# A graph-attention and expert block on one core: the experts' output bias through TensorE, their outputs kept by ScalarE

## Chip, core and metric

The kernel runs on one core of a Trainium2 chip. The metric is the device time of one execution in microseconds (us), and less is better. The engines are TensorE (PE, with its weight loads as PEld), VectorE (DVE), ScalarE (ACT), GpSimd (POOL) and SyncE (SP). A "q" behind a name (DVEq) means the engine's sequencer, which fetches, waits and dispatches. The granted clock is TensorE's, with 1.00 for 2.4 GHz and 0.50 for 1.2 GHz.

## What is computed

The block takes 3125 nodes of 256 features and 50000 edges. Two graph-attention layers come first. Then a gate, itself a small graph attention over the same edges, scores four experts for each node, and the two best are mixed:

```python
x = x + gnn(layernorm(x), edges)              # two attention layers
y = layernorm(x)
h = (y @ W_gat).reshape(N, 4, 4)              # gate: 4 heads, 4 experts
e = leaky_relu(a_src[src] + a_dst[dst])       # softmax over the edges into a node
scores = layernorm(agg + b_gat).reshape(N, 4, 4).mean(1)
w = softmax(top2(scores))
for ei in range(4):
    hh = gelu(y @ W1[ei] + b1[ei])            # 256 -> 512
    out += gate[ei] * (hh @ W2[ei] + b2[ei])  # 512 -> 256
x = x + out
```

The change concerns the last product, `hh @ W2[ei] + b2[ei]`, which the kernel computes for every node and every expert, before the gate is known.

## The kernel before, in words

The nodes are cut into 25 tiles of 125. The edges are sorted by their destination's tile and stand in 304 columns of 128 for the gate, four columns to a group, so 76 groups. After the two attention layers comes one long stage in which two things run side by side.

**The experts.** There are 100 units, one for each tile and expert; unit `m` is tile `m // 4` and expert `m % 4`. For a unit TensorE makes `hidden(m)` (L773, eight fp32 products of 125 columns, which show as 16 records, since an fp32 product is two passes), ScalarE's `gelu(m)` (L553) takes it through four Gelu activations into SBUF, TensorE's `back(m)` (L782) makes four fp32 products of 256 columns, eight records, into bank `4 + m % 4`, and VectorE's `keep_expert(m)` (L1193) adds the bias `b2` and writes the sum to `ob` in SBUF. SyncE spills `ob` to DRAM tile by tile (L367) and counts `freed` up. TensorE's order is `hidden(m + 2)`, `back(m)`, `hidden(m + 3)`, `back(m + 1)`, and so on. `back(m)` waits for `gelu(m)` and for `keep_expert(m - 4)`; `gelu(m)` waits for `hidden(m)` and `back(m - 4)`.

**The gate's minima.** GpSimd fetches the source rows of one column at a time with an indirect DMA (L416). ScalarE makes four masks a group (L561, `masks(g)`), in a ring of four groups: `masks(g)` waits until VectorE has finished group `g - 4`. VectorE's `lower(g)` loads two tile numbers of the group into registers (L1197, a TENSOR_LOAD in DVEq), waits for masks and rows, and for each of the four columns subtracts (L1207, into one of two buffers `apart`) and takes the minimum into `best` (L1214).

The order of the two kinds of work on ScalarE and VectorE is written down by `groups_before(m, lag, first)`, with two due times in us, `FETCHED = 5.02` for a group and `MADE = 4.05` for a unit. On ScalarE it puts each group's masks before some unit's gelu, for instance `masks(74)` before `gelu(93)` and `masks(75)` before `gelu(95)`; on VectorE it puts one or two calls of `keep_expert` between two groups.

When all minima are there, VectorE makes two one-hot blocks (L1228, `gate_S`), TensorE transposes `best` (L806), VectorE reduces the 25 tiles (L1236), and the rest of the gate and the final mixture follow, one after the other.

Of the kernel before, what the change touches and what calls it, by code (L numbers as in the profile page):

```python
# [14 lines left out]
def graph_block_kernel(nc, x, src, dst, W_P_w, W_P_b, W_pos, q1, k1, v1, ln1_s, ln1_b,  # L15
# [4 lines left out]
    ALU = mybir.AluOpType  # L20
# [4 lines left out]
    N, DM = x.shape  # L25
    NP, NT = 125, 25
# [20 lines left out]
    NX, HG = 4, 4  # L47
# [6 lines left out]
    RING = 4  # L54
    FAR = float(2 ** 50)
    FF = W1.shape[2]
    FC = FF // 128
# [4 lines left out]
    NG2 = T2 // G  # L62
    UNITS = NT * NX
# [11 lines left out]
    with ctx:  # L75
        def sb(name, shape, dt=f32):
            return ctx.enter_context(nc.sbuf_tensor(name, shape, dt))

        def sem(name):
            return ctx.enter_context(nc.semaphore(name))  # L80
# [15 lines left out]
        ones = sb("ones", [128, 128])  # L96
# [11 lines left out]
        w2_sb = region_a[:, 2 * NX * FF:2 * NX * FF + NQ * DM].rearrange("p (c n) -> p c n", n=DM)  # L108
# [10 lines left out]
        def parts(region, *sizes):  # L119

            at = 0
            for n in sizes:
                yield region[:, at:at + n]
                at += n
# [91 lines left out]
        t16, t16b, t4, b2_sb, ob, score, rank, e4, gate, t1, t1b = parts(  # L216
            region_k[:, :], NT * NF, NT * NF, NT * NX, NX * DM, 2 * NX * DM, NT * NX, NT * NX, NT * NX, NT * NX, NT, NT)
        of_chunks = ob
        b2_sb = b2_sb[0:NP, :].rearrange("p (e n) -> p e n", e=NX)
        ob = ob[0:NP, :].rearrange("p (r e n) -> p r e n", r=2, e=NX)  # L220
        hid = region_v[:, 0:RING * FC * NP].rearrange("p (r f n) -> p r f n", r=RING, f=FC)
        t16, t16b, score, rank, t4, e4, gate, t1, t1b = (
# [26 lines left out]
        bank = lambda i: PS[:, i, :]  # L249
# [6 lines left out]
        s_lists, s_x, s_w, s_w12 = sem("s_lists"), sem("s_x"), sem("s_w"), sem("s_w12")  # L256
# [17 lines left out]
        MS = {k: sem(f"s_m{k}") for k in ("hid", "gelu", "out", "evac", "spill", "freed", "acc", "own")}  # L274
# [33 lines left out]
        def groups_before(m, lag, first):  # L308

            after, until = (MADE * (k + lag) if 0 <= k < UNITS else (-1e9, 1e9)[k > 0] for k in (m - 1, m))  # L310
            return [g for g in range(NG2) if after <= due(g) - first < until]
# [7 lines left out]
        def _(sp):  # L319
# [28 lines left out]
            for e in range(NX):  # L348
                for k in range(2):
                    sp.dma_start(w1_sb[:, k, e * FF:(e + 1) * FF], W1[e, k * 128:(k + 1) * 128, :]).then_inc(s_w12, 16)  # L350
                sp.dma_start(w2_sb[:, e * FC:(e + 1) * FC, :], W2[e, :, :].rearrange("(c p) n -> p c n", p=128)).then_inc(s_w12, 16)
            sp.dma_start(b2_sb.rearrange("p e n -> p (e n)"), b2.rearrange("e n -> (e n)")[None, :].broadcast_to([NP, NX * DM])).then_inc(s_w12, 16)

            for c in range(NCH):

# [66 lines left out]
        def _(act):  # L422
# [71 lines left out]
            with act.Fori(0, J1 // (RD * U)) as it:  # L494
                for r in range(RD):
# [3 lines left out]
                    for u in range(U):  # L499
                        last = nc.scalar.activation(hot_part[0:P1, par, u, :], at_lane[0:P1, par, :, u], ACT.Copy,  # L500
                                                    scale=part_of[0][:, ds((it * RD + r) * U + u, 1)])
# [16 lines left out]
            for l in range(2):  # L518
                node_stage(l)
                meet(act, 1 + 2 * l)  # L520
                e = ES[l]
# [8 lines left out]
                with act.Fori(0, IT1) as it:  # L530
                    for r in range(R1):
                        g = it * R1 + r
# [13 lines left out]
            def gelu(m):  # L546

                ex = m % NX
                act.wait_ge(MS["hid"], m + 1)
                if m >= RING:  # L550
                    act.wait_ge(MS["out"], m - RING + 1)
                for f in range(FC):
                    last = nc.scalar.activation(hid[:, m % RING, f, :], bank(m % RING)[:, f * NP:(f + 1) * NP], ACT.Gelu, bias=b1c[:, ex * FC + f:ex * FC + f + 1])  # L553
                last.then_inc(MS["gelu"], 1)

            def masks(g):

                if g >= RING:
                    act.wait_ge(GS["own"], (g - RING + 1) * G)
                for j in range(G):  # L560
                    last = nc.scalar.activation(mask[:, g % RING, j, :], iota_n[:, :], ACT.Square, bias=far[:, g * G + j:g * G + j + 1], scale=FAR)  # L561
                last.then_inc(GS["mask"], 1)

            act.wait_ge(GS["far"], 1)
            for m in range(UNITS):
                for g in groups_before(m, 1, FETCHED * 2):
                    masks(g)
                gelu(m)
            for g in groups_before(UNITS, 1, FETCHED * 2):
                masks(g)  # L570

# [32 lines left out]
        def _(pe):  # L604
# [124 lines left out]
            for l in range(2):  # L729
                node_stage(l)  # L730
                meet(pe, 1 + 2 * l)
                e = ES[l]
# [16 lines left out]
                with pe.Fori(0, IT1) as it:  # L749
                    for r in range(R1):  # L750
                        g = it * R1 + r
# [25 lines left out]
            def back(m, ex):  # L777

                pe.wait_ge(MS["evac"], m + 1)
                pe.wait_ge(MS["gelu"], m + 1 + RING)  # L780
                for f in range(FC):
                    last = nc.tensor.matmul(bank(RING + ex)[0:NP, 0:DM], hid[:, ex, f, :], w2_sb[:, ex * FC + f, :], start=(f == 0), stop=(f == FC - 1))  # L782
                last.then_inc(MS["out"], 1)

            AHEAD = 2
# [2 lines left out]
            with pe.Fori(0, NT - 1) as t:  # L788
                for ex in range(NX):
                    to = ex + AHEAD  # L790
                    hidden(t * NX + to, t + to // NX, to % NX)
                    back(t * NX + ex, ex)
            for ex in range(NX):
                m = (NT - 1) * NX + ex
                if m + AHEAD < UNITS:
                    hidden(m + AHEAD, NT - 1, ex + AHEAD)
                back(m, ex)
# [4 lines left out]
            for t in range(NT):  # L802
                if t >= 8:
                    pe.wait_ge(GS["red"], t - 7)
                for h in range(HG):
                    last = nc.tensor.transpose(bank(t % 8)[0:NP, h * 128:(h + 1) * 128], best[:, t, h, :], ident[:, :])  # L806
# [48 lines left out]
        def _(dve):  # L855
            v = nc.vector
# [32 lines left out]
            def hot_tiles(i, to, step, u):  # L889
                P, T = (P1, P2)[i], (T1, T2)[i]  # L890
                return v.tensor_scalar(to, iota_t[0:P, 0:T], tcol[i][:, ds(step * U + u, 1)], None, ALU.is_equal)
# [75 lines left out]
            with dve.Fori(0, J1 // (RD * U)) as it:  # L967
                for r in range(RD):
# [8 lines left out]
                    for u in range(U // 2, U):  # L977
                        last = hot_tiles(0, hotT[0:P1, par, u, 0:T1], step, u)
# [119 lines left out]
            for l in range(2):  # L1098
# [9 lines left out]
                e = ES[l]  # L1108
# [10 lines left out]
                with dve.Fori(0, IT1) as it:  # L1119
                    for r in range(R1):  # L1120
                        g, par, rb = it * R1 + r, r % 2, r % RB1
# [62 lines left out]
            own.did(v.memset(best[:, :, :, :], BIG))  # L1184
            own.wait()

            def keep_expert(m):

                ex, t = m % NX, m // NX
                if ex == 0 and t >= 2:  # L1190
                    dve.wait_ge(MS["freed"], t - 1)
                dve.wait_ge(MS["out"], m + 1)
                v.tensor_tensor(ob[:, t % 2, ex, :], bank(RING + ex)[0:NP, 0:DM], b2_sb[:, ex, :], ALU.add).then_inc(MS["evac"], 1)  # L1193

            def lower(g):

                at = nc.values_load_multi_w_load_instructions(  # L1197
                    tmap[1][0:1, g * GP:(g + 1) * GP], engines=[v.engine], min_val=0, max_val=NT - 1,
                    skip_runtime_bounds_check_because="it counts up to 24 comparisons")[1]
                dve.wait_ge(GS["mask"], g + 1)  # L1200
                dve.wait_ge(s_rows[g % RING], (g // RING + 1) * 16 * G)
                for j in range(G + 1):
                    n = g * G + j
                    if j < G:
                        if n >= 2:
                            dve.wait_ge(GS["own"], n - 1)
                        v.tensor_tensor(apart[:, n % 2, :, :], mask[:, g % RING, j, :][:, None, :].broadcast_to([128, HG, NP]),  # L1207
                                        GAT[:, n, NF:DG][:, :, None].broadcast_to([128, HG, NP]), ALU.subtract).then_inc(GS["apart"], 1)
                    if j > 0:
                        m = best[:, ds(at[(j - 1) // 2], 1), :, :].rearrange("p a h n -> p (a h) n")  # L1210
                        dve.wait_ge(GS["apart"], n)
                        if n >= 2:
                            dve.wait_ge(GS["own"], n - 1)
                        v.tensor_tensor(m, apart[:, (n - 1) % 2, :, :], m, ALU.min).then_inc(GS["own"], 1)  # L1214

            dve.wait_ge(s_w12, 16 * (3 * NX + 1))
            for m in range(UNITS):
                for g in groups_before(m, 3, 0):
                    lower(g)
                keep_expert(m)  # L1220
            for g in groups_before(UNITS, 3, 0):
                lower(g)


            def gate_S(c):
                if c >= 4:
                    dve.wait_ge(GS["agg"], c - 3)
                v.tensor_tensor(Sg[c % 4], lane4[:, None, :, :].broadcast_to([128, CW // CB, 128, CB]),  # L1228
                                loc16[:, c * CW:(c + 1) * CW].rearrange("p (b j) -> p b j", j=CB)[:, :, None, :].broadcast_to([128, CW // CB, 128, CB]),
                                ALU.is_equal).then_inc(GS["S"], 1)  # L1230

            gate_S(0)
            gate_S(1)
            for t in range(NT):
# [19 lines left out]
            for i in range(1, NPART):  # L1254
# [3 lines left out]
                last = v.tensor_copy(adm16[0:NP, :, i, :], rest)  # L1258
# [71 lines left out]
            t, tb = t16[:, :, :], t16b[:, :, :]  # L1330
# [95 lines left out]
```

## Time and profile before

| | us |
|---|---|
| median of 3 runs | 2387.29 (2384.87 to 2389.35) |
| the profiled execution | 2386.86 |
| its span, first to last instruction | 2385.0 |

| engine | busy us in the span | share |
|---|---|---|
| PE | 1634.6 | 69% |
| DVE | 1686.7 | 71% |
| ACT | 930.9 | 39% |
| POOL | 1198.1 | 50% |

The shares are means over stages with different limits. The stage with the experts and the minima runs from about 1743 to 2187 us of the span, and only there does the change add or remove instructions, but for the size of one DMA before it.

### The profile page before, as it was taken

What the parts mean: (1) busy time and instruction counts of PE and PEld (TensorE: products, weight loads), DVE (VectorE), ACT (ScalarE), POOL (GpSimd) and SP (SyncE); (2) the same over time, 40 slices, a digit from 0 to 9 for tenths busy, and PEclk for the clock granted to TensorE, in tenths of its full rate; (3) what the DMA queues carried; (4) which work ended last, traced back from release to release, by engine and by line L of the source; (5) the groups of instructions that cost most, each with busy time, mean ns of one, the idle gap of its engine ahead of it and who ended that gap; (6) DMA issues with size and microseconds to landing.
All of it is one profiled execution on the core that took longest, in us unless ns stands there. A gap on an engine that the chain in (4) does not pass through costs nothing. (4 is left out here: it accounts for less than half of the span.)

```text
span 2385.0 us, 38729 instructions
## 1 busy us (share of the span) xinstructions
PE 1634.6 (69%) x10610; PEld 1368.9 (57%) x10611; DVE 1686.7 (71%) x3616; ACT 930.9 (39%) x2621; POOL 1198.1 (50%) x1190
## 2 busy tenths in 40 slices
PE   0699375777777776456777767763798888887660
PEld 0355154666666666246666666652597777776550
DVE  8999737666666665735555555546579999999768
ACT  0799243444444444232223222221254444442330
POOL 0000005777777777047777777770057777771000
PEclk9999687999999999679888888876589999999555
DMA  3000012333333336233333333364111111114404
GB/s 86 1 0 0 0 36 83 100 101 101 100 101 101 101 102 84 26 94 100 105 102 105 101 104 99 103 84 105 43 21 40 34 37 39 34 36 98 120 18 123
DMA packets 70362, 170.89 MB, mean 72 GB/s; under 512 B 22401, under 2 KB 31987, under 8 KB 70046
## 3 DMA queue, kind: packets, MB, share of 16 engines
q0 software_dynamic: 51968, 118.53, 20.5%
q1 hardware_dynamic: 17558, 48.46, 7.2%
q10 hardware_dynamic: 770, 3.20, 0.4%
q14 instruction: 47, 0.39, 0.1%
q8 instruction: 19, 0.31, 0.1%
HBM read 144.26 MB, written 25.85 MB: 71 GB/s over the span
## 5 line engine op out<-in xcount | busy, mean ns | idle before, releaser
L402 POOL DMA_INDIRECT region_k<-kv_tab,idx x880 | 879.7, 1000 | 726.7 <-SPq L283 459.3
L1139 DVE TENSOR_TENSOR region_a<-PS,region_k 128x512 f32<-128x512 f32 x220 | 152.2, 692 | 451.1 <-DMA region_k<-kv_tab,idx 423.3
L416 POOL DMA_INDIRECT region_c<-gate_tab,idx x304 | 317.6, 1045 | 232.9 <-DMA gate_tab<-hn 140.5
L712 PE MATMUL PS<-region_v,region_x 128*125 128x136 f32 x1760 | 335.3, 322 | 4.7 <-DVE region_v L1152 4.7
L702 PE MATMUL PS<-ident,region_x 128*125 128x128 bf16 x896 | 106.7, 246 | 314.5 <-DVE region_x L1111 313.4
L430 ACT COPY region_x<-PS 125x136 f32 x440 | 119.8, 272 | 472.4 <-PE PS L715 472.4
L712 PEld LDWEIGHTS PS<-region_v,region_x 128*125 128x125 f32 x1760 | 292.5, 228 | 6.2 <-DVE region_v L1152 6.1
L738 PE MATMUL PS<-region_c,region_v 125*128 x1776 | 289.1, 314 | 0.5 <-ACT region_v L525 0.5
L702 PEld LDWEIGHTS PS<-ident,region_x 128*125 128x125 bf16 x896 | 77.3, 148 | 360.9 <-DVE region_x L1111 349.5
L738 PEld LDWEIGHTS PS<-region_c,region_v 125*128 125x128 f32 x1776 | 252.8, 219 | 0.8 <-issue 0.8
L782 PE MATMUL PS<-region_a,region_v 128*125 128x256 f32 x800 | 198.0, 391 | 72.8 <-ACT region_v L553 38.3
L715 PE MATMUL PS<-region_x,ident 125*125 x880 | 217.3, 333 | 16.3 <-ACT region_x L430 2.0
L1214 DVE TENSOR_TENSOR region_x<-apart,region_x 128x500 f32 x304 | 205.3, 675 | 7.9
L1207 DVE TENSOR_TENSOR apart<-mask,region_c 128x500 f32<-128x500 bf16 x304 | 199.1, 676 | 5.5 <-ACT mask L561 0.2
L782 PEld LDWEIGHTS PS<-region_a,region_v 128*125 128x125 f32 x800 | 143.6, 189 | 100.5 <-ACT region_v L553 46.6
L773 PEld LDWEIGHTS PS<-region_b,region_a 128*128 128x128 f32 x1600 | 196.5, 194 | 6.0 <-ACTq L283 0.6
L773 PE MATMUL PS<-region_b,region_a 128*128 (+1 forms) x1600 | 196.7, 277 | 0.6 <-ACTq L544 0.6
L525 ACT CAST region_v<-PS 125x512 f32<-125x512 bf16 x224 | 129.5, 578 | 152.7 <-PE PS L702 152.2
L715 PEld LDWEIGHTS PS<-region_x,ident 125*125 125x125 f32 x880 | 156.3, 220 | 49.5 <-issue 49.1
L561 ACT ACTIVATE mask<-iota,far 128x125 bf16<-128x125 f32 x304 | 96.5, 391 | 215.3 <-DVE region_x L1214 215.3
L634 PE MATMUL PS<-region_b,region_k 125*128 125x440 f16 x400 | 143.8, 360 | 41.7 <-ACT region_k L500 41.6
L500 ACT ACTIVATE region_k<-region_k,region_c 125x128 f16<-125x128 f16 x400 | 168.0, 526 | 0.9 <-DVE region_k L887 0.9
(228 smaller groups left out, 2615.8 us busy)
## 6 DMA issues: line engine op xcount, KB each, us to landing
region_k<-kv_tab,idx POOLq DMA_INDIRECT x880
expert_tab<-region_k SPq DMA_DIRECT2D x25, 448.0 KB
region_a<-expert_tab SPq DMA_DIRECT2D x13, 448.0 KB
kv_tab<-region_b SPq DMA_DIRECT2D x10, 560.0 KB
region_c<-gate_tab,idx POOLq DMA_INDIRECT x304
region_x<-in_x SPq DMA_DIRECT2D x1, 2800.0 KB
x_tab<-region_x SPq DMA_DIRECT2D x5, 560.0 KB
region_x<-x_tab SPq DMA_DIRECT2D x1, 2800.0 KB
```

What stands on the lines that cost most here:

```text
L402: nc.gpsimd.indirect_dma_start(out=kv[:, g % RB1, j, :], out_offset=None, in_=kv_tab, in_offset=bass.IndirectOffsetOnAxis(ap=idx[0][:, g * ...
L416: nc.gpsimd.indirect_dma_start(out=GAT[:, c, :], out_offset=None, in_=gate_tab, in_offset=bass.IndirectOffsetOnAxis(ap=idx[1][:, c:c + 1], ...
L500: last = nc.scalar.activation(hot_part[0:P1, par, u, :], at_lane[0:P1, par, :, u], ACT.Copy, scale=part_of[0][:, ds((it * RD + r) * U + u, ...
L702: last = nc.tensor.transpose(bank16(par)[0:S_.shape[2], j * 128:(j + 1) * 128], S_[:, j, :], ident16[:, :])
L712: nc.tensor.matmul(bank(4 + u)[0:stationary.shape[2], 0:width], stationary[:, j, :], part, start=(j == 2 * u and i == 0), stop=False)
L715: nc.tensor.matmul(b, ident[0:NP, 0:NP], flat(sums[:, ds(at[u], 1), :]), start=False, stop=True).then_inc(e["agg"], 1)
L738: last = nc.tensor.matmul(bank(2 + par)[:, j * 128:(j + 1) * 128], ST[:, par, j, :], flat(Q[:, ds(at[j // 2], 1), :]), start=True, stop=True)
L773: last = nc.tensor.matmul(bank(ex)[:, f * NP:(f + 1) * NP], w1_sb[:, a, q * 128:(q + 1) * 128], yT[:, a, ds(t * NP, NP)], start=(a == 0), ...
L782: last = nc.tensor.matmul(bank(RING + ex)[0:NP, 0:DM], hid[:, ex, f, :], w2_sb[:, ex * FC + f, :], start=(f == 0), stop=(f == FC - 1))
L1139: o.did(v.tensor_tensor(prod[:, :, :], bank(2 + par).rearrange("p (j d) -> p j d", j=G), kv[:, rb, :, 0:D], ALU.mult))
L1207: v.tensor_tensor(apart[:, n % 2, :, :], mask[:, g % RING, j, :][:, None, :].broadcast_to([128, HG, NP]), GAT[:, n, NF:DG][:, :, None].bro ...
L1214: v.tensor_tensor(m, apart[:, (n - 1) % 2, :, :], m, ALU.min).then_inc(GS["own"], 1)
```

## The change

The bias is no longer added behind the product. `b2` now lies in one row of SBUF instead of 125 copies, and `back(m)` begins with a one-row product, a row of ones times the expert's row of `b2`, into which the four products are then accumulated. `keep_expert` moves from VectorE to ScalarE and is a plain copy out of PSUM; it stands behind `gelu(m)` for unit `m - 2`, and the last two stand behind the loop. VectorE's loop over the groups has nothing between the groups any more. Since the one-hot blocks of `gate_S` share memory with the hidden values, VectorE now waits for the last `back` before the first `gate_S`. The table of due times is not touched.

```diff
-        b2_sb = b2_sb[0:NP, :].rearrange("p (e n) -> p e n", e=NX)
+        b2_sb = b2_sb[0:1, :].rearrange("p (e n) -> p e n", e=NX)
...
-            sp.dma_start(b2_sb.rearrange("p e n -> p (e n)"), b2.rearrange("e n -> (e n)")[None, :].broadcast_to([NP, NX * DM])).then_inc(s_w12, 16)
+            sp.dma_start(b2_sb.rearrange("p e n -> p (e n)"), b2.rearrange("e n -> (e n)")[None, :]).then_inc(s_w12, 16)
...
+            def keep_expert(m):
+
+                ex, t = m % NX, m // NX
+                if ex == 0 and t >= 2:
+                    act.wait_ge(MS["freed"], t - 1)
+                act.wait_ge(MS["out"], m + 1)
+                nc.scalar.copy(ob[:, t % 2, ex, :], bank(RING + ex)[0:NP, 0:DM]).then_inc(MS["evac"], 1)
+
...
                 gelu(m)
+                if m >= 2:
+                    keep_expert(m - 2)
+            for m in range(UNITS - 2, UNITS):
+                keep_expert(m)
...
                 pe.wait_ge(MS["gelu"], m + 1 + RING)
+                nc.tensor.matmul(bank(RING + ex)[0:NP, 0:DM], ones[0:1, 0:NP], b2_sb[:, ex, :], start=True, stop=False)
                 for f in range(FC):
-                    last = nc.tensor.matmul(bank(RING + ex)[0:NP, 0:DM], hid[:, ex, f, :], w2_sb[:, ex * FC + f, :], start=(f == 0), stop=(f == FC - 1))
+                    last = nc.tensor.matmul(bank(RING + ex)[0:NP, 0:DM], hid[:, ex, f, :], w2_sb[:, ex * FC + f, :], start=False, stop=(f == FC - 1))
...
-            def keep_expert(m):
-
-                ex, t = m % NX, m // NX
-                if ex == 0 and t >= 2:
-                    dve.wait_ge(MS["freed"], t - 1)
-                dve.wait_ge(MS["out"], m + 1)
-                v.tensor_tensor(ob[:, t % 2, ex, :], bank(RING + ex)[0:NP, 0:DM], b2_sb[:, ex, :], ALU.add).then_inc(MS["evac"], 1)
-
...
-            dve.wait_ge(s_w12, 16 * (3 * NX + 1))
-            for m in range(UNITS):
-                for g in groups_before(m, 3, 0):
-                    lower(g)
-                keep_expert(m)
-            for g in groups_before(UNITS, 3, 0):
+            for g in range(NG2):
                 lower(g)
...
+            dve.wait_ge(MS["out"], UNITS)
             gate_S(0)
```

On VectorE, the boundary between two groups in the middle of the stage, before: the last two minima of a group, the kept expert, the load of the next group's tile numbers, the next subtractions (`s_gown` counts minima, `s_gapart` subtractions, `s_mout` the products of `back`).

```order
L1214 ISA [waits s_gown,s_gapart]
L1214 TENSOR_TENSOR region_x<-apart,region_x 128x500
L1214 TENSOR_TENSOR region_x<-apart,region_x 128x500 [waits s_gown,s_gapart]
L1193 TENSOR_TENSOR region_k<-PS,region_k 125x256 [waits s_mout]
L1197 TENSOR_LOAD tmap
L1207 TENSOR_TENSOR apart<-mask,region_c 128x500 [waits s_gown,s_rows2,s_gmask]
L1207 TENSOR_TENSOR apart<-mask,region_c 128x500 [waits s_gown]
```

The same place now, where the lines have moved down by five:

```order
L1219 ISA [waits s_gown,s_gapart]
L1219 TENSOR_TENSOR region_x<-apart,region_x 128x500
L1219 TENSOR_TENSOR region_x<-apart,region_x 128x500 [waits s_gown,s_gapart]
L1202 TENSOR_LOAD tmap
L1212 TENSOR_TENSOR apart<-mask,region_c 128x500 [waits s_gown,s_rows2,s_gmask]
L1212 TENSOR_TENSOR apart<-mask,region_c 128x500 [waits s_gown]
```

The addition between the groups is gone; the load of the tile numbers and the three waits behind it stand as they did.

On ScalarE in the middle of the stage, before: the masks of a group and the activations of the units between them.

```order
L561 ACTIVATE mask<-iota,far 128x125 [waits s_gown]
L561 ACTIVATE mask<-iota,far 128x125 x3
L553 ACTIVATE region_v<-PS,b1c 128x125 [waits s_mout,s_mhid]
L553 ACTIVATE region_v<-PS,b1c 128x125 x3
L553 ACTIVATE region_v<-PS,b1c 128x125 [waits s_mout,s_mhid]
L553 ACTIVATE region_v<-PS,b1c 128x125 x3
L561 ACTIVATE mask<-iota,far 128x125 [waits s_gown]
L561 ACTIVATE mask<-iota,far 128x125 x3
```

The same kind of place now:

```order
L569 ACTIVATE mask<-iota,far 128x125 [waits s_gown]
L569 ACTIVATE mask<-iota,far 128x125 x3
L553 ACTIVATE region_v<-PS,b1c 128x125 [waits s_mout,s_mhid]
L553 ACTIVATE region_v<-PS,b1c 128x125 x3
L562 COPY region_k<-PS 125x256 [waits s_mout]
L553 ACTIVATE region_v<-PS,b1c 128x125 [waits s_mout,s_mhid]
L553 ACTIVATE region_v<-PS,b1c 128x125 x3
L562 COPY region_k<-PS 125x256 [waits s_mout]
L569 ACTIVATE mask<-iota,far 128x125 [waits s_gown]
L569 ACTIVATE mask<-iota,far 128x125 x3
```

A copy that waits for a `back` stands behind each unit's activations; the masks keep their places among the units.

## Rows read from the trace of the kernel before

**Rows 1.** The page's chain that ended last: shares of the span by line.

```profile
DVE region_x L1214 8%; DVE apart L1207 3%; DVE region_x L1397 2%; ACT region_x L577 1%; PE PS L658 1%; PE PS L836 1%; PE PS L828 1%; PE PS L815 1%; PE PS L673 1%; DVE region_k L1193 1%; DVE mx L1236 1%; PE PS L649 1%; DVEq L1197 1%; DVE st L992 0%; DVE region_x L1184 0%
```

**Rows 2.** Busy time by stretch: stretch, length, PE, PEld, DVE, ACT, POOL (instructions), granted clock, DMA.

```profile
1800.00:1850.00 50.00, 41.06 (x269) 37.12 (x267) 48.45 (x84) 22.44 (x81) 38.72 (x38) 1.00 0.19 39
```

**Rows 3.** Waits from 1745 to 2190: who, for whom, us in total, times, longest.

```profile
ACT mask L561 <- DVE region_x L1214: 215.3, 71, 3.6
```

**Rows 4.** Timeline of VectorE at the stage's start: start, us, line, operation, tiles, count.

```profile
1758.69 0.76 DVE L1193 TENSOR_TENSOR region_k<-PS,region_k 125x256 f32<-125x256 f32 x2
1759.61 1.33 DVE L1207 TENSOR_TENSOR apart<-mask,region_c 128x500 f32<-128x500 bf16 x2 [0.15 <-ACT mask L561]
...
1765.17 1.26 DVE L1207 TENSOR_TENSOR apart<-mask,region_c 128x500 f32<-128x500 bf16 x2
...
1770.32 0.75 DVE L1193 TENSOR_TENSOR region_k<-PS,region_k 125x256 f32<-125x256 f32 x2
1770.99 1.26 DVE L1207 TENSOR_TENSOR apart<-mask,region_c 128x500 f32<-128x500 bf16 x2
...
1776.48 1.26 DVE L1207 TENSOR_TENSOR apart<-mask,region_c 128x500 f32<-128x500 bf16 x2
```

**Rows 5.** Timeline of VectorE at the stage's end.

```profile
2177.88 1.26 DVE L1207 TENSOR_TENSOR apart<-mask,region_c 128x500 f32<-128x500 bf16 x2
...
2181.67 1.46 DVE L1214 TENSOR_TENSOR region_x<-apart,region_x 128x500 f32 x2
...
2187.01 0.42 DVE L1193 TENSOR_TENSOR region_k<-PS,region_k 125x256 f32<-125x256 f32 x1 [2.56 <-PE PS L782]
2187.35 2.35 DVE L1228 TENSOR_TENSOR region_v<-lane,loc 128x2048 bf16<-128x2048 bf16 x2
```

**Rows 6.** Chain that ended last, in order of time, 1880.5 to 1883: start, us, what.

```profile
1881.41 0.06 DVE region_x L1214
...
1881.54 0.52 DVEq L1197
1882.06 0.10 DVE region_k L1193
...
1882.28 0.02 DVEq L1213
...
1882.34 0.67 DVE apart L1207
```

**Rows 7.** Timeline of TensorE from 1750: one unit's back, hidden, the next back.

```profile
1750.02 1.89 PE L782 MATMUL PS<-region_a,region_v 128*125 128x256 f32 x8
1751.75 1.95 PE L773 MATMUL PS<-region_b,region_a 128*128 x16
1753.53 1.89 PE L782 MATMUL PS<-region_a,region_v 128*125 128x256 f32 x8
```

**Rows 8.** Line L782: records, ns shortest/median/longest, first and last start.

```profile
L782 PE MATMUL PS<-region_a,region_v x800: 378/380/791, 1750.0 to 2186.6; 128*125 128x256 f32 x160
```

**Rows 9.** Timeline of TensorE from 36: fp32 products over 125, 25 and 24 rows.

```profile
37.60 0.62 PE L613 MATMUL PS<-cnt,before 125*125 125x25 f32 x2
38.15 0.61 PE L614 MATMUL PS<-before,tiles_b 25*125 25x25 f32 x2
39.45 0.89 PE L617 MATMUL PS<-region_c,ones 24*1 24x220 f32 x2 [0.69 <-DVE region_c L939]
```

**Rows 10.** Line L463: ScalarE's copy of 256 columns out of PSUM, in ns.

```profile
L463 ACT COPY region_b<-PS x50: 372/378/381, 313.2 to 1033.7; 125x256 f32 x40, 125x256 f32<-125x256 f32 x10
```

**Rows 11.** Timeline of ScalarE: a group's masks, a unit's gelu.

```profile
1776.27 1.27 ACT L561 ACTIVATE mask<-iota,far 128x125 bf16<-128x125 f32 x4 [3.55 <-DVE region_x L1214]
1777.44 1.10 ACT L553 ACTIVATE region_v<-PS,b1c 128x125 f32<-128x125 f32 x4
```

**Rows 12.** Line L416: the row fetches, ns, first and last start.

```profile
L416 POOL DMA_INDIRECT region_c<-gate_tab,idx x304: 940/997/1455, 1748.4 to 2157.4; - x152
```

**Rows 13.** Waits of SyncE's queue from 1740: the spills until they land.

```profile
SPq L369 <- DMA expert_tab<-region_k: 63.3, 25, 3.0
```

## The prediction, made before the run

> **What bounds the kernel now.** I read the page's chain first, then busy time by stretch, then the waits and the timelines of the stage with the experts. In the chain the largest lines of the whole program are VectorE's minimum and subtraction, L1214 and L1207 [rows 1]. In a stretch of that stage VectorE is busy 48.45 of 50 us, TensorE 41.06 at a granted clock of 1.00, ScalarE 22.44 [rows 2]. ScalarE's masks waited 215.3 us for VectorE's minima [rows 3]: all others are paced by VectorE. So the stage ends when VectorE has done its 76 groups and kept the last experts, and what VectorE loses or gains there the end sees.
>
> VectorE's own pace: from the first subtraction of one group to that of the next it is 5.82 us where two experts are kept between (1765.17 to 1770.99) and 5.49 where one is (1770.99 to 1776.48) [rows 4]. So a second kept expert costs 0.33 us. The first subtractions of groups 0 and 75 start at 1759.61 and 2177.88, 418.27 us apart over 75 steps [rows 4, 5]; 75 x 5.49 is 411.75, and the other 6.5 are second experts in 18 of the steps (18 x 0.33 = 5.9) and a few slow ones.
>
> **What leaving out the kept experts gives VectorE.** The tempting sum is 100 x 0.33 = 33 us. The chain speaks against it for the first expert of each step. At a boundary with one kept expert, the last minimum starts at 1881.41, the sequencer's load of the next tile numbers (L1197) runs from 1881.54 for 0.52 to 1882.06, the last semaphore step stands at 1882.28, and the next subtraction starts at 1882.34 [rows 6]: 0.93 after the last minimum, with the addition standing in that time beside the load. The load and the waits stay where they were. Without the addition, only its own wait and dispatch go from ahead of the load: of the 0.13 between minimum and load I leave 0.04, which is about what lies between the last semaphore's end (1882.30) and its instruction (1882.34). Then the next subtraction comes 0.04 + 0.52 + 0.28 = 0.84 after the minimum instead of 0.93, and a step takes 5.49 - 0.09 = 5.40. The bounds are 5.49 (nothing is gained on a first expert) and 5.16 (5.49 - 0.33, the engine alone decides).
>
> The first subtraction stays at about 1759.6: the fill of `best` ends just ahead of 1758.69 [rows 4], and the load follows it in both kernels. Then group 75 starts at 1759.6 + 75 x 5.40 = 2164.6 instead of 2177.88, a gain of 13.3 us. Its body is unchanged, 2181.67 + 1.46 - 2177.88 = 5.25 [rows 5], so the minima end at 2169.9. Behind them there were the last additions and a wait of 2.56 us for TensorE's last product; the one-hot block L1228 started at 2187.35, 4.2 us after the minima [rows 5]. Now it follows them directly, if the last `back` is done by then: 2169.8 against 2187.35, together 17.5 us.
>
> **What the one-row product costs TensorE.** Not shown in the trace: an fp32 product over one row. Like the others it should be two passes. A unit takes 3.51 us in a dense stretch, 1.73 for the eight records of `back` and 1.78 for `hidden` [rows 7], so 0.216 for a pass of 256 columns; two passes are 0.43. Below that I don't go: L617's two passes over 24 rows and 220 columns took 0.89 alone, so few rows are not quicker [rows 9]. That is also the way to the upper bound, 0.89 x 256/220 = 1.04, the price if nothing around it overlapped. The nearest row for a change in the number of rows is L614 (25 rows) behind L613 (125): it starts at 38.15, when L613's two passes end at 38.22 [rows 9], so the passes overlap across the change, if only by 0.07. I take 0.50: 0.43 and a little for two changes in each unit.
>
> TensorE run without any wait would end its last `back` at 1750.02 + 100 x 3.51 - 3 x 1.78 (three `hidden` lie ahead of 1750) = 2095.7 plus 100 times the price [rows 7]: 2145.7 at 0.50. In the middle it has 4.01 us a unit, and four groups of 5.40 carry about five units, so 21.6 us for 20.05: it keeps up. At the end it is close. `masks(74)` waits for group 70, which ends five steps before the minima, at 2142.9; with masks 1.27 and gelu 1.10 [rows 11] unit 93's `back` can start at 2145.3, and from there TensorE has seven `back` and four `hidden`, 7 x 2.23 + 4 x 1.78 = 22.7: the end is 2168.0, 1.9 us ahead of the minima. The whole 50 us of new products are thus covered by waits that TensorE had; if that cover goes (from a price of about 0.74), each further 0.1 us costs 10 us.
>
> **The copy on ScalarE, and the rest.** A copy of 256 columns out of PSUM takes 0.38 [rows 10]. A step then holds on ScalarE one mask group of 1.27 and 1.25 units of gelu and copy, 1.25 x (1.10 + 0.38) = 1.9, about 3.1 of 5.40 us. The new wait is for `back(m - 2)`; queued behind it are the next masks, for which VectorE waits. They are released by group g - 4 and needed at the end of group g - 1, three steps or 16 us later, so the copy's wait is hidden. `back(m)` needs the copy of unit m - 4, which stands ahead of everything that ScalarE may be held up in for unit m. The spill of the last tile starts after the last copy and lands in about 2.5 us (63.3 / 25) [rows 13]; VectorE needs it only behind the 25 reductions. GpSimd's last fetch starts at 2157.4 and takes 1 us [rows 12]; with a landing like the spill's the last rows are there at 2160.9, and group 75 now asks for them at 2164.6. A fetch that is slower by 0.03 over all 304 would show with about 5 us. The smaller DMA of `b2` is over long before: nothing.
>
> **Sum.** 2386.86 - 13.3 - 4.2 = 2369.3 for the profiled execution. That lies 0.43 under the median of the runs, so 2369.8 on the median's scale.
>
> **Rivals.**
> (a) The load isn't in the way and the engine alone decides: 75 x 5.16 = 387 puts the one-hot blocks at 2151.8, with TensorE at 2145.7 or a little later; 35.5 us less, 2351.8. The load's place in the chain speaks against it [rows 6].
> (b) TensorE empties at each change between one row and 125. A record of L782 lasts 0.38 [rows 8] and starts 0.216 after the last, so 0.16 of it is hidden; shown twice in a unit, the price is 0.43 + 0.33 = 0.76, TensorE has no wait left, its last `back` ends at 2095.7 + 76 = 2171.7, and the one-hot blocks follow: 15.6 us less, 2371.7. Around it, prices of 0.74 to 0.86 give 2370 to 2381.7. The overlap of L614 with L613 speaks against it [rows 9]; one row is still fewer than 25.
> The Trainium skill (TensorEngine Tiling (Array Packing), section Key Properties) says that changing the tiling mode, unlike changing the tile, drains TensorE. If a one-row product counts as another mode, that is rival (b), 2371.7; by the overlap in the rows it would be 2369.8.
> (c) Slower: the one-row product stands alone with its whole length, 1.04. TensorE then sets the end, 2095.7 + 104 = 2199.7, which is 12.4 us after 2187.35: 2399.7. It decides from a price of 0.92, where TensorE ends as late as VectorE did; 0.2% slower (4.8 us) begins at 0.97. For it speaks that this is how L617 ran [rows 9]; against it, that L617 had an empty engine around it, and 100 products here stand in a dense stream.
> (d) The change doesn't do what it says: the copies wait so long on ScalarE that masks come late. It costs nothing until they are 16 us late; I give it nothing of its own.
>
> **How the numbers follow.** Forecast with its small errors (a step of 5.36 to 5.45, late rows, 2364 to 2376): 0.62. (a): 0.07. (b) and its surroundings up to 2382: 0.18. Prices of 0.87 to 0.96, within 0.2% of before: 0.06. (c): 0.07. A measurement of this kernel can tell about 0.2% (4.8 us) from no change. Faster is 0.62 + 0.07 + 0.18 = 0.87, same 0.06, slower 0.07. The range leaves out (a) and what lies above (b): 2361 to 2381.
>
> **What would show it.** The step between groups at 5.40 us, with VectorE idle about 0.16 us behind each last minimum and no addition there. L1228 at about 2170, behind the last minimum. Ten records a `back`, 2.1 to 2.3 us. TensorE's last `back` one to three us ahead of the last minimum. ScalarE's masks still waiting for VectorE. The forecast is wrong if steps are 5.16, or if VectorE waits for the last `back` ahead of L1228, or if the subtractions wait for rows or masks.

## The result

| | us |
|---|---|
| before, median of 5 runs | 2387.29 (2382.95 to 2389.35) |
| changed kernel, median of 5 runs | 2378.56 (2373.69 to 2383.43) |
| ratio | 0.9968, 95% interval 0.9952 to 0.9983 |

The change saves 8.7 us, 0.3%, half of the 17.5 that were forecast, and about the 9 us of its stage. The profiled execution of the changed kernel took 2383.43, the slowest of the five; the layers ahead of the stage took 6 us longer in it than in the profile of before. So I compare the stage, from the first `hidden` to the one-hot blocks, and not the spans.

The stage's first `hidden`, in the timelines of TensorE, before and changed:

```profile
1743.13 7.06 PE L773 MATMUL PS<-region_b,region_a 128*128 128x125 f32 x48 [0.56 <-ACTq L544]
```

```profile
1749.17 7.71 PE L785 MATMUL PS<-region_b,region_a 128*128 128x125 f32 x48 [0.56 <-ACTq L544]
```

The stage's end on VectorE in the changed kernel, where before stands in [rows 5]:

```profile
2163.87 1.46 DVE L1219 TENSOR_TENSOR region_x<-apart,region_x 128x500 f32 x2
2165.35 1.27 DVE L1212 TENSOR_TENSOR apart<-mask,region_c 128x500 f32<-128x500 bf16 x2
...
2169.14 1.46 DVE L1219 TENSOR_TENSOR region_x<-apart,region_x 128x500 f32 x2
2184.07 2.36 DVE L1228 TENSOR_TENSOR region_v<-lane,loc 128x2048 bf16<-128x2048 bf16 x2 [13.47 <-PE PS L795]
```

The stage took 2187.35 - 1743.13 = 444.2 us before and 2184.07 - 1749.17 = 434.9 now, 9.3 less. VectorE was done with its minima at 2170.60, and then waited 13.47 us for TensorE's last `back`.

Busy time by stretch in the changed kernel, for [rows 2], with the same columns:

```profile
1800.00:1850.00 50.00, 50.00 (x298) 41.99 (x297) 47.84 (x76) 28.16 (x95) 38.42 (x39) 1.00 0.21 39
```

The waits from 1745 to 2190 of the changed kernel, for [rows 3]:

```profile
ACT region_k L562 <- PE PS L795: 143.2, 100, 2.2
...
DVE region_v L1228 <- PE PS L795: 13.5, 1, 13.5
...
DVE apart L1212 <- ACT mask L569: 1.6, 3, 0.9
```

TensorE is busy 50.00 of 50 us at a granted clock of 1.00, where it had been busy 41.06; from 1750 to 2160 it is 410.00 of 410. ScalarE's masks no longer wait for VectorE, and its copies wait for TensorE instead. The bound has passed from VectorE to TensorE.

The timeline of TensorE in the changed kernel, one unit from a one-row product (L793) to the next, for [rows 7]:

```profile
2124.43 0.69 PE L793 MATMUL PS<-region_k,ones 1*125 1x256 f32 x2
2125.06 1.99 PE L795 MATMUL PS<-region_a,region_v 128*125 128x256 f32 x8
2126.88 1.95 PE L785 MATMUL PS<-region_b,region_a 128*128 x16
2128.76 0.69 PE L793 MATMUL PS<-region_k,ones 1*125 1x256 f32 x2
```

A unit takes 4.33 us instead of 3.51: the product itself 0.63 (2124.43 to 2125.06), `back` 1.82 instead of 1.73 and `hidden` 1.88 instead of 1.78. The price of the one-row product is 0.82, not 0.50 (four units in a row, from 2120.11 to 2137.41, give 4.325 a unit and a price of 0.815). Two passes at their pace would be 0.43; the other 0.38 lies around them. A pass is here one of the two records that the trace shows for an fp32 product.

### The profile page after: what moved, and what is told of

Read it like the earlier page. It is cut to its first block and busy times, and to the rows that moved or that the text cites. A ratio compares the mean times of both kernels' runs of the same rounds, so it can differ in the third digit from the quotient of the medians.

```text
span 2381.5 us, 39128 instructions
## 1 busy us (share of the span) xinstructions
PE 1702.1 (71%) x10810; PEld 1399.2 (59%) x10811; DVE 1660.8 (70%) x3516; ACT 971.4 (41%) x2721; POOL 1191.7 (50%) x1190
## 5 line engine op out<-in xcount | busy, mean ns | idle before, releaser
L416 POOL DMA_INDIRECT region_c<-gate_tab,idx x304 | 308.5, 1015 | 236.5 <-DMA gate_tab<-hn 144.1
L750 PE MATMUL PS<-region_c,region_v 125*128 x1776 | 296.4, 319 | 0.5 <-ACT region_v L525 0.5
L750 PEld LDWEIGHTS PS<-region_c,region_v 125*128 125x128 f32 x1776 | 260.0, 224 | 0.8 <-issue 0.8
L1165 DVE TENSOR_TENSOR region_v<-region_k,region_v 128x512 f32<-128x512 f32 x220 | 151.4, 688 | 27.1 <-ACT region_v L535 26.4
```

The lines of the kernel that those rows point to most:

```text
L416: nc.gpsimd.indirect_dma_start(out=GAT[:, c, :], out_offset=None, in_=gate_tab, in_offset=bass.IndirectOffsetOnAxis(ap=idx[1][:, c:c + 1], ...
L750: last = nc.tensor.matmul(bank(2 + par)[:, j * 128:(j + 1) * 128], ST[:, par, j, :], flat(Q[:, ds(at[j // 2], 1), :]), start=True, stop=True)
```

## The experiments

**Is it the row, or any fifth product?** The first rival explanation to "one row" was that any further product, with new weights and another start of the accumulation, costs that much. The bias can also be made by a product over all 125 rows, the identity times 125 copies of `b2`.

```diff
-        b2_sb = b2_sb[0:1, :].rearrange("p (e n) -> p e n", e=NX)
+        b2_sb = b2_sb[0:NP, :].rearrange("p (e n) -> p e n", e=NX)
...
-                nc.tensor.matmul(bank(RING + ex)[0:NP, 0:DM], ones[0:1, 0:NP], b2_sb[:, ex, :], start=True, stop=False)
+                nc.tensor.matmul(bank(RING + ex)[0:NP, 0:DM], ident[0:125, 0:NP], b2_sb[0:125, ex, :], start=True, stop=False)
```

The DMA of `b2` is again the broadcast of before.

> The bias product over 125 rows instead of one: the identity times 125 copies of b2, everything else as in the changed kernel. Theory 1, the one-row product costs 0.81 us because TensorE has to change between one active row and 125 and back: this product then costs two passes of 0.216, 0.43 us, the unit on TensorE takes 3.94 us instead of 4.33, TensorE no longer ends the stage, VectorE's 76 steps of 5.27 us do (the stage from the first hidden to the one-hot blocks takes about 421 us instead of 435), and the time is about 2365. Theory 2, any fifth product in front of the four costs 0.8 us (new weights, a group of accumulation opened by another operand): the unit stays at 4.33 us and the time at 2378.

Measured: 2366.53 us, ratio to before 0.9905, interval 0.9888 to 0.9921, against 0.9968 for the changed kernel. TensorE's timeline:

```profile
2000.27 1.95 PE L785 MATMUL PS<-region_b,region_a 128*128 x16
2002.05 0.61 PE L793 MATMUL PS<-region_k,ident 125*125 125x256 f32 x2
2002.50 1.89 PE L795 MATMUL PS<-region_a,region_v 128*125 128x256 f32 x8
2004.23 1.95 PE L785 MATMUL PS<-region_b,region_a 128*128 x16
```

From 2000.27 to 2004.23 the unit takes 3.96, with 0.45 for the product. VectorE's end of the stage:

```profile
2158.29 1.46 DVE L1219 TENSOR_TENSOR region_x<-apart,region_x 128x500 f32 x2
2159.76 1.27 DVE L1212 TENSOR_TENSOR apart<-mask,region_c 128x500 f32<-128x500 bf16 x2
...
2163.55 1.46 DVE L1219 TENSOR_TENSOR region_x<-apart,region_x 128x500 f32 x2
2164.93 2.35 DVE L1228 TENSOR_TENSOR region_v<-lane,loc 128x2048 bf16<-128x2048 bf16 x2
```

The one-hot blocks follow the last minimum at once, and VectorE sets the end. With the first `hidden` at 1744.96 the stage is 420.0 us, 24 less than before. A fifth product is not dear; a one-row product is.

**No product at all.** The line of the product is left out, and the first of the four starts the accumulation, so the bias is missing from the result.

```diff
-                nc.tensor.matmul(bank(RING + ex)[0:NP, 0:DM], ones[0:1, 0:NP], b2_sb[:, ex, :], start=True, stop=False)
...
-                    last = nc.tensor.matmul(bank(RING + ex)[0:NP, 0:DM], hid[:, ex, f, :], w2_sb[:, ex * FC + f, :], start=False, stop=(f == FC - 1))
+                    last = nc.tensor.matmul(bank(RING + ex)[0:NP, 0:DM], hid[:, ex, f, :], w2_sb[:, ex * FC + f, :], start=(f == 0), stop=(f == FC - 1))
```

> The bias is left out altogether, with the copy on ScalarE as in the changed kernel. Both theories: the unit on TensorE needs 3.51 us, VectorE's steps of 5.27 us set the stage, about 421 us, time about 2365. If it is clearly below the kernel with the product over 125 rows, that product isn't hidden. If it is as slow as the changed kernel, the copy on ScalarE and not the product is what holds the stage.

Measured: 2370.66 us, ratio 0.9920, interval 0.9904 to 0.9937; the stage 422.1 us. It is not faster than with the 125-row product, whose 45 us are therefore wholly hidden (the 2 us between the two stages are two more slow loads of tile numbers, of which more below), and the copy on ScalarE is not what held the changed kernel.

**How many rows make the difference?** The same product runs over the first 65 rows, and in another kernel over the first 64; the bias then reaches only that many nodes of a tile. The edit against the 125-row kernel, for 65:

```diff
-                nc.tensor.matmul(bank(RING + ex)[0:NP, 0:DM], ident[0:125, 0:NP], b2_sb[0:125, ex, :], start=True, stop=False)
+                nc.tensor.matmul(bank(RING + ex)[0:NP, 0:DM], ident[0:65, 0:NP], b2_sb[0:65, ex, :], start=True, stop=False)
```

> The bias product over 65 rows of the identity and of 125 copies of b2, so that the bias reaches only the first 65 nodes of a tile. Theory 1 with a threshold at 64 rows (what is over 64 runs as the whole array): the product costs 0.43 us, unit 3.94 us, as over 125 rows. Theory 1 without a threshold, any difference in rows costs: 0.8 us, unit 4.33.

> The bias product over 64 rows of the identity, so that the bias reaches only the first 64 nodes of a tile. Theory 1 with a threshold at 64 rows: 0.8 us a product, unit 4.33 us on TensorE, TensorE without a wait through the stage and about 435 us of stage. If it costs 0.43 us, the change of mode begins below 64 rows or isn't the cause.

Measured, one run each: 2361.56 us with 65 rows, 2386.97 with 64, stages of 419.9 and 435.3 us. TensorE's timeline with 65 rows:

```profile
1997.20 1.95 PE L785 MATMUL PS<-region_b,region_a 128*128 x16
1998.98 0.62 PE L793 MATMUL PS<-region_k,ident 65*125 65x256 f32 x2
1999.44 1.89 PE L795 MATMUL PS<-region_a,region_v 128*125 128x256 f32 x8
2001.17 1.95 PE L785 MATMUL PS<-region_b,region_a 128*128 x16
```

and with 64:

```profile
2000.69 1.95 PE L785 MATMUL PS<-region_b,region_a 128*128 x16
2002.56 0.69 PE L793 MATMUL PS<-region_k,ident 64*125 64x256 f32 x2
2003.18 1.99 PE L795 MATMUL PS<-region_a,region_v 128*125 128x256 f32 x8
2005.01 1.95 PE L785 MATMUL PS<-region_b,region_a 128*128 x16
```

One row of 65 taken away turns a unit of 3.97 us into one of 4.32 and costs the stage 15 us, and 64 rows cost what one row costs. Nothing else differs between these two kernels. The timeline of the weight loads (PEld) shows where the time goes, with 65 rows:

```profile
1998.91 0.29 PEld L793 LDWEIGHTS PS<-region_k,ident 65*125 65x125 f32 x2
1999.23 1.70 PEld L795 LDWEIGHTS PS<-region_a,region_v 128*125 128x125 f32 x8
```

and with 64:

```profile
2002.56 0.29 PEld L793 LDWEIGHTS PS<-region_k,ident 64*125 64x125 f32 x2
2003.18 1.59 PEld L795 LDWEIGHTS PS<-region_a,region_v 128*125 128x125 f32 x8 [0.34 <-issue]
```

With 65 rows the weights start to load ahead of their products, by 0.07 us for the bias (1998.91 against 1998.98) and by 0.21 for `back` (1999.23 against 1999.44). With 64 rows each load starts only together with its product, at 2002.56 and 2003.18: on the way into the narrow product and out of it nothing is loaded ahead. What the array itself does in that time no trace shows.

The Trainium skill (TensorEngine Tiling (Array Packing), sections Tiling Modes and Key Properties) has row modes of 64 and 32 rows beside the whole array, and says that a change of mode drains TensorE. The step between 65 and 64 rows agrees with it; the price here is 0.38 us for a pair of changes.

**Is it the change, or each narrow product?** The one-row product twice, one behind the other:

```diff
                 nc.tensor.matmul(bank(RING + ex)[0:NP, 0:DM], ones[0:1, 0:NP], b2_sb[:, ex, :], start=True, stop=False)
+                nc.tensor.matmul(bank(RING + ex)[0:NP, 0:DM], ones[0:1, 0:NP], b2_sb[:, ex, :], start=False, stop=False)
```

> The changed kernel with its one-row product issued twice, one behind the other (the bias is added twice). Theory 1, what costs is the change between one row and 125: the second product stays in the mode and costs its two passes alone, 0.43 us; unit 4.76 us, stage about 478, time about 2422. Theory 3, every one-row product costs 0.81 us by itself: unit 5.14 us, stage about 516, time about 2460.

Measured, one run: 2425.77 us, the stage 478.2, as the first theory had it.

```profile
2002.05 1.95 PE L785 MATMUL PS<-region_b,region_a 128*128 x16
2003.93 0.69 PE L793 MATMUL PS<-region_k,ones 1*125 1x256 f32 x2
2004.46 0.59 PE L794 MATMUL PS<-region_k,ones 1*125 1x256 f32 x2
2004.98 1.99 PE L796 MATMUL PS<-region_a,region_v 128*125 128x256 f32 x8
2006.81 1.39 PE L785 MATMUL PS<-region_b,region_a 128*128 x11
```

The unit is 2002.05 to 2006.81, 4.76 us: the second product added 0.43, its two passes and nothing more. The remaining 0.38 is paid once for going in and coming out.

**Does only the price matter?** The 125-row product twice, by the same edit:

```diff
                 nc.tensor.matmul(bank(RING + ex)[0:NP, 0:DM], ident[0:125, 0:NP], b2_sb[0:125, ex, :], start=True, stop=False)
+                nc.tensor.matmul(bank(RING + ex)[0:NP, 0:DM], ident[0:125, 0:NP], b2_sb[0:125, ex, :], start=False, stop=False)
```

> The 125-row product issued twice (the bias is added twice): 0.86 us of product a unit and no change of mode, so nearly the price of the one-row product. If only the price to TensorE decides, the unit is 4.37 us, TensorE ends the stage after about 439 us and the time is about 2384, as with one row; if the change of mode did harm beyond its own length, it is clearly faster than that.

Measured: the stage 440.2 us, the unit 4.38. The one run took 2393.76, of which 10.9 us are a later start of the stage (first `hidden` at 1754.02 instead of 1743.13). Without any change of mode, nearly the same length of work on TensorE (4.38 against 4.33) ends the stage in the same way; no other harm is needed to explain the changed kernel.

**One half of the change alone.** The kernel before, with the one-row product, and VectorE copying where it added:

```diff
+                nc.tensor.matmul(bank(RING + ex)[0:NP, 0:DM], ones[0:1, 0:NP], b2_sb[:, ex, :], start=True, stop=False)
...
-                v.tensor_tensor(ob[:, t % 2, ex, :], bank(RING + ex)[0:NP, 0:DM], b2_sb[:, ex, :], ALU.add).then_inc(MS["evac"], 1)
+                v.tensor_copy(ob[:, t % 2, ex, :], bank(RING + ex)[0:NP, 0:DM]).then_inc(MS["evac"], 1)
```

> One half of the change alone: the kernel before with the one-row product in front of the four, and VectorE copying instead of adding. TensorE's unit needs 4.33 us when dense, VectorE's steps stay at 5.4 to 5.8 us with the copies between. By the sums TensorE alone would be done 434 us after the first hidden and VectorE after 444; each now waits for the other in turn, so 444 to 455 us of stage and a time of 2387 to 2398: no gain, or a loss. A gain would mean that leaving VectorE's additions in place doesn't matter.

Measured: ratio 1.0009, interval 0.9994 to 1.0024, the stage 445.1 us.

```profile
2177.21 1.46 DVE L1215 TENSOR_TENSOR region_x<-apart,region_x 128x500 f32 x2
2178.58 1.41 DVE L1194 COPY region_k<-PS 125x256 f32<-125x256 f32 x4
2183.91 0.42 DVE L1194 COPY region_k<-PS 125x256 f32<-125x256 f32 x1 [3.92 <-PE PS L783]
2184.25 2.35 DVE L1229 TENSOR_TENSOR region_v<-lane,loc 128x2048 bf16<-128x2048 bf16 x2
```

While VectorE keeps the experts, the 82 us that the products add to TensorE are hidden in its waits, and a copy costs VectorE what the addition did (0.42). All the gain comes from taking this work off VectorE, and the dear product takes back part of it.

**The load of the tile numbers.** On top of the 125-row product, the load for group g + 1 is issued ahead of the last minimum of group g.

```diff
+                    if j == G:
+                        later = meanwhile()
                     if j > 0:
                         m = best[:, ds(at[(j - 1) // 2], 1), :, :].rearrange("p a h n -> p (a h) n")
...
+            at = tile_numbers(0)
             for g in range(NG2):
-                lower(g)
+                at = lower(g, at, lambda: tile_numbers(g + 1) if g + 1 < NG2 else None)
```

> The kernel with the 125-row product, and VectorE loads the tile numbers of the next group before the last minimum of the group instead of behind it. If the load is what stands between two groups, a step falls from 5.27 to the engine's own 5.16 to 5.17 us, the stage from 420 to about 412.5 and the time from 2366 to about 2359, with TensorE still ending before the minima. If the load isn't in the way, 5.27 and 2366 stay. In the prediction the load was put down at 0.24 us a step (5.40 against 5.16).

Measured: 2366.18 us, ratio 0.9887, interval 0.9866 to 0.9907, not to be told from the kernel without it (0.9905); the stage 417.5 us. A step:

```profile
2102.11 1.46 DVE L1223 TENSOR_TENSOR region_x<-apart,region_x 128x500 f32 x2
2103.48 1.26 DVE L1214 TENSOR_TENSOR apart<-mask,region_c 128x500 f32<-128x500 bf16 x2
```

The next subtraction starts 0.09 before the last minimum ends instead of 0.01 behind it (2158.29 + 1.46 to 2159.76 in the kernel with 125 rows). Most steps fell from 5.27 to 5.16, as expected, but 17 of the 76 loads took over 0.6 us, and stood in front of a minimum:

```profile
L1202 DVEq TENSOR_LOAD <-tmap x76: 522/528/1621, 1764.8 to 2160.2; - x76
```

Of the 7.5 us that were expected of the stage 2.5 came. Of 76 loads, one took over 0.6 us in the kernel before, 13 in the changed kernel (up to 1.29), four with the 125-row product (three of them 1.56 to 1.60), six without a product, and here 17, 16 of them 1.41 to 1.62. What makes a load slow wasn't tried and stays open. Five of the six runs lie between 2365.0 and 2370.4, and one is at 2353.11; that one has no profile, so whether its loads were quick isn't known.

## Why the prediction was half right

**What bounds the kernel, and that VectorE's pace is what the change frees: right.** The stage got shorter by what the path of its last engine allowed, nothing behind the stage changed (from the one-hot blocks to the end 197.7 us before, 197.4 after), and the fetches of rows, the copies and the masks were hidden as worked out: VectorE waited 1.6 us for masks in all.

**The price of the one-row product: wrong, and this decides the result.** "I take 0.50" should have been 0.82. The prediction named VectorE's wait for the last `back` ahead of the one-hot blocks as a sign of being wrong; it came, with 13.47 us. With 0.82 the same sum gives the result: 2095.7 + 82 = 2177.7 for the last `back`, 9.7 us ahead of 2187.35, where the stage measured 9.3. Rival (b) had this mechanism, and put its price at 0.76 and the time at 2371.7; the prices around it, 0.74 to 0.86, take in the measured one. So the measured median lies inside the stated range because that took in a rival, not because the path that was forecast held. Rival (b) got a chance of 0.18, since I read the one row that bore on it the wrong way. I took it as evidence against a drain that L614, over 25 rows, starts 0.07 us before L613, over 125 rows, ends [rows 9]. The changed kernel shows what such a number means: there `hidden` ends at 2126.88 + 1.95 = 2128.83 and the one-row product starts at 2128.76, also 0.07 before. With 125 rows the product starts at 2002.05, 0.17 before `hidden` ends at 2002.22. The ends of products are modelled, and in these dense rows each overlaps the next start; the question was how much they overlap without a change, and the answer to that was in [rows 7, 8] (records of 0.38 at a pace of 0.216, so 0.16). An overlap of 0.07 was how the trace looks across the dear change, and no sign of its absence.

**TensorE's cover: its rule right, its limit too high.** I wrote that the cover goes from a price of about 0.74 on, and each further 0.1 costs 10 us. The 0.74 stood on steps of 5.40; with the 5.27 that were measured the minima end at 1759.6 + 75 x 5.27 + 5.25 = 2160.1, and the same sum puts the limit at about 0.64. At 0.82 it was gone by either. The 125-row product at 0.45 stayed under it: its last `back` ended at 2163.56 and the last minimum at 2165.01, 1.5 us apart, where 1.9 was worked out. The 125-row product twice, at 0.87, lost it.

**The step of VectorE: a term mis-sized, hidden in the result.** I forecast 5.40, with a subtraction 0.84 behind the start of the last minimum; it was 5.27. The last minimum of a group starts at 2148.53 in the kernel with 125 rows and the next subtraction follows at 2149.23, 0.70 behind, as its chain in order of time shows:

```profile
2148.53 0.69 DVE region_x L1219
2149.22 0.01 issue
2149.23 0.09 DVE apart L1212
```

The timeline of VectorE before, at the boundary of [rows 6], had the reason:

```profile
1880.63 1.46 DVE L1214 TENSOR_TENSOR region_x<-apart,region_x 128x500 f32 x2
1882.00 0.42 DVE L1193 TENSOR_TENSOR region_k<-PS,region_k 125x256 f32<-125x256 f32 x1
1882.34 1.26 DVE L1207 TENSOR_TENSOR apart<-mask,region_c 128x500 f32<-128x500 bf16 x2
```

VectorE was never idle there: the addition starts before the minima end (2 records, to 1882.09), and the subtraction before the addition ends (1882.42). The load, done at 1882.06, held up nothing. The semaphore step at 1882.28 in [rows 6], which I took for the last wait ahead of the subtraction, belongs to the instruction behind it: the sequencer had already handed the subtraction over to a busy engine. So the addition had cost its whole 0.33, and without it the load costs 0.11 us a step over the engine's 5.16, not 0.24. Over 75 steps the 0.13 are 10 us, which the changed kernel couldn't use, because TensorE ended last. The kernel with 125 rows could: VectorE sets its end, and its stage is 420.0 us, where my sum had 2169.8 - 1743.13 = 426.7 for that case. Three of its steps, those with the slow loads, took 6.30 to 6.33, about 3 us together, and these are what is missing to the 10.

**The naive 33 us, rival (a)**, didn't come in the changed kernel for a reason that I hadn't given it: not the load but TensorE. With TensorE's price out of the way (125 rows) 24 us of the stage came. What that lacks of the 35.5 of (a) is the load after all: 75 x 0.11 = 8 us, and about 3 in the three slow steps.

## What to carry to other kernels

A product with little to compute is not cheap for that. In the dense stream of TensorE here, between products over 125 and 128 rows, it cost its two passes, 0.43 us, and with 1 row as with 64 another 0.38 for the change there and back. Filled up to 65 or 125 rows with an identity and copies of the bias it took no more passes, and the same bias came 15 us cheaper over 100 units. And before work is moved onto an engine that is busy for four fifths of a stage, sum its dense time over the whole stage: TensorE had 444 - 351 = 93 us without work before, and there the 82 us of one-row products were hidden. In a stage shortened to 420 it has 69, and by the sum above about 64 of them can be had; 45 us of products fitted, 82 didn't, and nothing between was tried.

## What I had not expected of the hardware

The edge lies exactly between 64 and 65 rows: units of 4.32 and 3.97 us for one row of difference. And the sequencer's load of two numbers, 0.53 us in most cases, took up to 1.6 us in others, in 3 of 76 cases in its old place (the 125-row kernel) and in 16 of 76 ahead of the last minimum. Moving it won 0.11 us in most steps and lost about 0.55 in the others (5.71 instead of 5.16).
